# A four-layer kernel on one core: indirect transfers spread over the expert blocks, first expert weights copied by VectorE

## The chip, the cores and the metric

The kernel runs on one core of a Trainium2 chip. A core has a matrix engine, TensorE (PE in the profile; its weight loads are listed apart as PEld), VectorE (DVE), ScalarE (ACT), GpSimd (POOL) and SyncE (SP), each with an instruction queue of its own that runs in order. The engines wait for each other through semaphores. Transfers are carried by 16 DMA engines; here they are issued by SP and, where a list of row numbers steers them (indirect transfers), by POOL. The metric is device time in microseconds (us), the median of several runs. PE's clock has two levels, 2.4 and 1.2 GHz; the profile gives the granted clock as a share of the upper one.

## What is computed

Four layers act on x of shape (2, 1024, 128), called batch 0 and batch 1 below. Each layer is `x = x + s(norm(x)) * silu(f(norm(x)))` with another pair of s and f. The change lies in layer 1: s is a Mamba-like recurrence, and f a mixture of experts, of which each token uses two of eight:

```python
normed = hidden_states * rsqrt(var + 1e-08) * norm_weight
shared = maximum(normed @ sw1 + sb1, 0.0) @ sw2 + sb2
probs = sigmoid(flat @ router_w.T)
scores, idx = top_k(probs, 2)                   # 2 of E = 8 experts per token
w = scores / (sum(scores, axis=-1, keepdims=True) + 1e-06)
h = maximum(einsum('td,edh->teh', flat, ew1) + eb1, 0.0)   # ew1: (8, 128, 512)
eo = einsum('teh,eho->teo', h, ew2) + eb2                  # ew2: (8, 512, 128)
routed = einsum('teo,te->to', eo, comb)         # comb: w at the two experts, else 0
return shared + routed
```

## The kernel before

**Expert blocks.** The kernel computes only the two chosen experts per token. The tokens of a batch are sorted by expert into a table in HBM, `slots_in`, of 23 blocks of 128 rows (`NBLK`), each block of one expert; the two batches make 46 blocks (k = 0 to 45). Blocks are loaded in groups of four (q = 0 to 11, six per batch). For each block PE does two products: `first(k)` multiplies the block with the expert's first weights (128x512, four matmuls into two PSUM banks, `hb`), and `second(k)` the result with its second weights. Between them DVE (line 2096, a pair of instructions, milestone `hidb`) and ACT add the bias and clip at zero, one bank each. PE's order in step k is `first(k)`, then `second(k - 2)`, then what is interleaved there. The banks for `first` come from a ring of four ("quick"), two per block, which interleaved products use too; a product waits until its bank has been read.

**What is interleaved.** The table `BESIDE` names for each k the pieces of other work that every engine advances by one step behind its own part of block k: F1 is batch 1's norm and routing, M the Mamba recurrence (M1.0: batch 1, first half), S the shared expert, C1 the weights of the experts turned, G0 the gathers of batch 0, T0 the tail of batch 0 (weighing the gathered rows, transposes on PE, the new x), N0 the entry of layer 2 for batch 0 (norm and gates). `FIRST` orders the work ahead of block 0.

**Who moves what.** POOL scatters the normalized token rows into `slots_in` (line 2448: 16 indirect transfers per batch, eight row groups times two experts per token), batch 0 ahead of the blocks and batch 1 in one run in F1's last step, k = 9. SP loads each group's rows back (line 470), in sorted order. SP also loads each block's first weights from HBM (line 485, 256 KB, into a ring of four): it waits until block k - 4 no longer needs the place, reads the expert's number into a register (line 483) and issues the transfer at that offset. The second weights stay in SBUF, and PE reads the expert's number itself (line 745). DVE evicts a finished group (line 2106), and POOL stores it in `slots_out` (line 2482). Then POOL gathers each token's two rows (line 2471, 16 per batch): batch 0's in the steps G0, all before step 28; batch 1's later, between instructions of layer 2. POOL also does a product for Mamba (line 2461, two instructions per half). DVE weighs the gathered rows in lines 2040 and 2043.

**Layer 3.** Its packed weights (`w3t`, 1840.5 KB, and `w_out3`) are loaded at the start. The first that uses them is the routing product of `entry3`, in batch 0's second half of layer 2.

Every matmul is recorded at line 544, and every ScalarE activation at line 1157.

Of the kernel before, what the change touches and what calls it, by code (L numbers as in the profile page):

```python
# [27 lines left out]
P = 128  # L28
# [36 lines left out]
def blocks_in(g, c):  # L65
# [91 lines left out]
def four_layers(nc, known, x_in, cf, cb, p0, s0, p1, b1, s1, eb2, ew1, ew2, p2, bg, p3, wout3, out):  # L157

    everything = {}
    with ExitStack() as ctx:  # L160
# [37 lines left out]
        sum3 = sb("sum3", [P, 3, C * NE], BF16)  # L198
        sum_r = sb("sum_r", [P, C * NE])
        sum_t = sb("sum_t", [3 * C * NE, P], BF16)  # L200
        w3t = sb("w3", [P, columns(PACK3)[1]])
        w_out3 = sb("w_out3", [DK, D])
# [192 lines left out]
        first_in = [sem(f"first_in_{i}") for i in range(4)]  # L395
# [26 lines left out]
        with nc.Block() as block:  # L422
# [18 lines left out]
            def _(sp):  # L441
# [3 lines left out]
                for name, pieces in (  # L445
# [5 lines left out]
                        ("experts", ((w_ew2[:].rearrange("p (e j d) -> p e j d", e=E1, j=HJ), ew2),))):  # L451
# [6 lines left out]
                for name, pieces in (("two", ((w2t[:], p2), (constb[:], cb))),  # L458
                                     ("three", ((w3t[:], p3), (w_out3[:], wout3)))):
                    for dst, src in pieces:  # L460
                        sp.dma_start(dst, src).then_inc(ready[name], 16)
# [12 lines left out]
                for k in range(B * NBLK):  # L474
                    n = k // NBLK
                    if k % NBLK == 0:
                        sp.wait_ge(*at_of(n, "block_e"))
                        if n:
                            load_rows(n * NSB)
                            load_rows(n * NSB + 1)  # L480
                    if k >= 4:
                        sp.wait_ge(*at_of(0, "hb", k - 4, 1))
                    e = nc.values_load(block_e[0:1, n, k % NBLK:k % NBLK + 1], engines=[mybir.EngineType.SP], min_val=0,
# [3 lines left out]
                    if k == 3:  # L487
                        load_rows(0)
                        load_rows(1)
                    for q in range(B * NSB):  # L490
                        if q % NSB >= 2 and k == blocks_of(q)[0] - 2:
                            load_rows(q)
# [2121 lines left out]
```

## Time and profile before

| | us |
|---|---|
| three runs | 709.21, 709.4, 716.84 |
| median | 709.4 |
| the profiled execution | 716.98 |
| its span, first to last instruction | 715.2 |

Busy shares of the span: PE 90%, DVE 61%, ACT 51%, POOL 28%. The expert blocks start at 118.9 us. All rows shown further down come from the profiled execution. In a timeline, instructions of one line and form that follow each other are merged into one row: start, length, engine, line, operation, output and inputs, their number, and in brackets the idle time before the row with what ended it. A matmul of fp32 is two instructions, so a block's half of four matmuls is x8 in a row, and the pair of line 2096 is x2.

### The profile page before, as it was taken

What the parts mean: (1) busy time and instruction counts of PE and PEld (TensorE: products, weight loads), DVE (VectorE), ACT (ScalarE), POOL (GpSimd) and SP (SyncE); (2) the same over time, 40 slices, a digit from 0 to 9 for tenths busy, and PEclk for the clock granted to TensorE, in tenths of its full rate; (3) what the DMA queues carried; (4) which work ended last, traced back from release to release, by engine and by line L of the source; (5) the groups of instructions that cost most, each with busy time, mean ns of one, the idle gap of its engine ahead of it and who ended that gap; (6) DMA issues with size and microseconds to landing.
All of it is one profiled execution on the core that took longest, in us unless ns stands there. A gap on an engine that the chain in (4) does not pass through costs nothing. (4 is left out here: it accounts for less than half of the span.)

```text
span 715.2 us, 12248 instructions
## 1 busy us (share of the span) xinstructions
PE 646.2 (90%) x4114; PEld 411.4 (58%) x4114; DVE 434.5 (61%) x940; ACT 365.2 (51%) x845; POOL 197.4 (28%) x194
## 2 busy tenths in 40 slices
PE   6999899999998999889988998898979988899896
PEld 2785434797766666556656544453656666544353
DVE  1837665574349256745867587656865676666654
ACT  4412685536674524576477343452576478353331
POOL 2000075036272006645557000000147136300000
PEclk9957999999999999979999999999999999999999
DMA  8900031265544211000000000000000000000000
GB/s 312 350 1 0 0 100 62 89 188 176 169 135 141 71 45 35 23 0 2 23 9 2 0 1 0 16 0 16 2 0 3 1 1 2 0 1 0 16 1 15
DMA packets 24044, 35.95 MB, mean 50 GB/s; under 512 B 2792, under 2 KB 14800, under 8 KB 23472
## 3 DMA queue, kind: packets, MB, share of 16 engines
q1 hardware_dynamic: 21008, 27.95, 11.8%
q0 software_dynamic: 2976, 7.21, 3.5%
q8 instruction: 35, 0.57, 0.3%
q14 instruction: 25, 0.20, 0.1%
HBM read 25.98 MB, written 9.18 MB: 49 GB/s over the span
## 5 line engine op out<-in xcount | busy, mean ns | idle before, releaser
L1157 ACT ACTIVATE arena<-bank 128x512 f32<-128x512 f32 (+8 forms) x224 | 125.6, 565 | 135.0 <-PE bank L544 62.3
L544 PE MATMUL bank<-arena,w 128*64 128x128 f32 (+2 forms) x528 | 147.1, 427 | 7.5 <-ACT arena L1157 6.6
L1157 ACT ACTIVATE arena<-bank,arena 128x128 f32<-128x128 f32 (+1 forms) x244 | 87.8, 386 | 95.3 <-PE bank L544 49.6
L544 PE MATMUL bank<-arena 64*128 64x256 f32 (+8 forms) x832 | 117.8, 344 | 2.3 <-ACT arena L1157 2.1
L544 PEld LDWEIGHTS bank<-arena 64*128 64x128 f32 (+4 forms) x832 | 78.5, 179 | 31.5 <-issue 14.6
L544 PE MATMUL bank<-xn_b,w 128*128 128x512 f32 (+1 forms) x192 | 92.0, 603 | 4.9 <-DVE arena L2358 3.5
L544 PEld LDWEIGHTS bank<-arena,w 128*128 128x128 f32 (+1 forms) x528 | 62.1, 165 | 44.6 <-issue 28.5
L544 PE MATMUL bank<-arena,work 128*128 128x128 f32 x624 | 81.9, 278 | 4.9 <-DVE arena L2096 2.7
L544 PEld LDWEIGHTS bank<-arena,work 128*128 128x128 f32 x624 | 75.6, 192 | 15.7 <-issue 14.2
L2518 POOL TENSOR_TENSOR arena<-arena,g2s 128x512 f32<-128x512 f32 x16 | 16.9, 1059 | 156.2 <-ACT work L1157 110.9
L2448 POOL DMA_INDIRECT slots_in<-arena x32 | 33.8, 1055 | 94.9 <-ACT arena L1157 86.5
L544 PEld LDWEIGHTS bank<-xn_b,w 128*128 128x128 f32 (+1 forms) x192 | 34.8, 191 | 42.9 <-issue 29.2
L2358 DVE SCALAR_TENSOR_TENSOR arena<-arena,bank 128x512 f32<-128x512 f32 x36 | 24.7, 687 | 43.5 <-ACT arena L1157 43.2
L544 PE MATMUL bank<-w_ew,arena 128*128 x368 | 49.1, 277 | 0.3 <-issue 0.2
L2536 POOL TENSOR_TENSOR arena<-arena 128x512 f32<-128x512 f32 x32 | 33.3, 1040 | 51.7 <-DVE arena L2255 48.6
L544 PEld LDWEIGHTS bank<-w_ew,arena 128*128 128x128 f32 x368 | 44.8, 192 | 1.1 <-issue 0.9
L2544 POOL TENSOR_TENSOR arena<-arena,const 128x512 f32<-128x512 f32 x32 | 40.6, 1268 | 3.9 <-PE bank L544 3.9
L544 PE MATMUL bank<-w,xn_a 128*32 128x256 f32 (+3 forms) x576 | 40.7, 383 | 0.3 <-DVE arena L1790 0.3
L2242 DVE COPY_PREDICATED bank<-const,bank 128x512 f32<-128x512 uint32 x32 | 22.3, 696 | 27.4 <-PE bank L544 26.9
L2096 DVE TENSOR_SCALAR arena<-bank,arena 128x128 f32<-128x128 f32 x92 | 27.6, 343 | 17.9 <-PE bank L544 17.8
L2471 POOL DMA_INDIRECT work<-slots_out,arena x32 | 34.3, 1070 | 10.9 <-issue 7.3
L911 PE MATMUL bank<-const,arena 128*128 128x128 f32 x128 | 21.3, 291 | 15.9 <-POOL arena L2536 13.7
(223 smaller groups left out, 893.6 us busy)
## 6 DMA issues: line engine op xcount, KB each, us to landing
work<-in_ew SPq DMA_DIRECT2D x46, 256.0 KB, 3.0
slots_in<-work SPq DMA_DIRECT2D x2, 1472.0 KB, 17.6
arena<-slots_in SPq DMA_DIRECT2D x10, 256.0 KB, 3.9
slots_out<-arena POOLq DMA_DIRECT2D x10, 256.0 KB, 2.8
w_ew<-in_ew SPq DMA_DIRECT2D x1, 2048.0 KB, 11.8
w<-in_p SPq DMA_DIRECT2D x1, 1840.5 KB, 10.1
w<-in_p SPq DMA_DIRECT2D x1, 1297.0 KB, 10.4
w<-in_p SPq DMA_DIRECT2D x1, 1092.0 KB
```

Source lines behind the costliest of these rows:

```text
L544: return nc.tensor.matmul(o, lhsT, rhs, start=start, stop=stop, skip_group_check=True)
L911: i = nc.tensor.transpose(o[:, k * P:(k + 1) * P], prob[:, m % 3, k], ident[:])
L1157: return nc.scalar.activation(o, i, f, bias=bias, scale=scale, **kw)
L2096: v.tensor_scalar(hidb[:, k % 3, j], psum("hb", k, 0)[:, cs(j)], bias[:, k // NBLK, k % NBLK, j:j + 1], 0.0, ALU.add, ALU.max).then_inc(*s ...
L2242: v.copy_predicated(both[:, :, 1], older.rearrange("p (a k) -> p a k", a=1).to_broadcast([P, 4, L * NE]), both[:, :, 0]).then_inc(*step())
L2358: v.scalar_tensor_tensor(h3[:, i % 2], tg3[:, i % 2], 1.0, psum("gate3", g, k)[:], ALU.add, ALU.mult).then_inc(*step("hg3", g, k))
L2448: pool.indirect_dma_start(slots_in[n], bass.IndirectOffsetOnAxis(dest[:, n, k, c:c + 1], 0), tok[:, c], None).then_inc(scattered[n], 16)
L2471: pool.indirect_dma_start(fetched[:, c, k], None, slots_out[n], bass.IndirectOffsetOnAxis(dest[:, n, k, c:c + 1], 0)).then_inc(fetched_sem ...
L2518: nc.gpsimd.tensor_tensor(mix[:, c % 2, 1], grown[:, c % 2, :, :, 1:L + 1].rearrange("p e b t -> p b e t"), g2s[:, c * 16:(c + 1) * 16].re ...
L2536: nc.gpsimd.tensor_tensor(prob[:, m % 3], prob[:, m % 3], smx[:, m % 4, 8:12].rearrange("p (a b) -> p a b", b=1).to_broadcast([P, 4, L * N ...
L2544: nc.gpsimd.tensor_tensor(pt0[:, n % 2].rearrange("p k (j q) -> p (k j) q", q=L), raw[:, n % 3].rearrange("p k (j q) -> p (k j) q", q=L), ...
```

## The change

1. The first weights of all eight experts (`w_ew1`, 2 MB) are loaded once at the start, ahead of the second weights. SP's 46 loads are gone. DVE now reads the expert's number into a register and copies the 512 columns into the ring (`weights_in(k + 2)` at the head of step k, two of them ahead of block 0), and `first(k)` waits for this copy.
2. SP's queue holds only the loads of row groups in this stage.
3. Batch 1's scatters move from F1's last step to steps 12 to 19, two per step; batch 0's gathers from G0 to steps 26 to 33, two per step. Each waits (`paced`) for PE: the first of a step for the second half of `hb` of block k, the other for `second(k - 2)`.
4. In `BESIDE`, T0 moves from steps 31 to 35 to 31, 34, 35, 36 and 37, and N0 from 36, 37, 39, 41 and 42 to 38, 39, 40, 42 and 43.
5. To make room, layer 3's weights share the place of `w_ew1` and are loaded by SP after the last copy and the last gather of group 1 of both batches; three small tiles of layer 2's gates lie in layer 0's weights.

```diff
-          24: ("G0", "G0"), 25: ("G0", "G0"), 26: ("M1.1", "G0", "G0"), 27: ("M1.1", "G0", "G0"),
-          28: ("M1.0",), 29: ("M1.1",), 30: ("C1",), 31: ("T0",), 32: ("T0",), 33: ("M1.1", "T0"), 34: ("T0",),
-          35: ("T0",), 36: ("M1.0", "S1.0", "N0"), 37: ("S1.1", "N0"), 38: ("M1.1",), 39: ("S1.1", "N0"), 40: ("M1.0",),
-          41: ("S1.1", "N0"), 42: ("M1.1", "N0")}
+          26: ("M1.1",), 27: ("M1.1",),
+          28: ("M1.0",), 29: ("M1.1",), 30: ("C1",), 31: ("T0",), 33: ("M1.1",), 34: ("T0",),
+          35: ("T0",), 36: ("M1.0", "S1.0", "T0"), 37: ("S1.1", "T0"), 38: ("M1.1", "N0"), 39: ("S1.1", "N0"),
+          40: ("M1.0", "N0"), 41: ("S1.1",), 42: ("M1.1", "N0"), 43: ("N0",)}
+SCATTER, GATHER = range(12, 20), range(26, 34)
...
-        w3t = sb("w3", [P, columns(PACK3)[1]])
-        w_out3 = sb("w_out3", [DK, D])
...
+        w_late = sb("w_late", [P, E1 * H1])
+        w_ew1 = w_late[:, 0:E1 * H1]
+        w3t = w_late[:, 0:columns(PACK3)[1]]
...
                 sp.wait_ge(ready["blank"], 16 * B)
-                for k in range(B * NBLK):
...
-                    if k >= 4:
-                        sp.wait_ge(*at_of(0, "hb", k - 4, 1))
-                    e = nc.values_load(block_e[0:1, n, k % NBLK:k % NBLK + 1], engines=[mybir.EngineType.SP], min_val=0,
-                                       max_val=(E1 - 1) * H1)
-                    sp.dma_start(ring1[:, k % 4], ew1.rearrange("p e h -> p (e h)")[:, bass.ds(e, H1)]).then_inc(
-                        first_in[k % 4], 16)
...
+                for q in range(B * NSB):
+                    load_rows(q)
+                sp.wait_ge(*at_of(0, "w1in", B * NBLK - 1))
+                sp.wait_ge(fetched_sem[1], 16 * 2 * C * B)
+                for dst, src in ((w3t, p3), (w_out3, wout3)):
+                    sp.dma_start(dst, src).then_inc(ready["three"], 16)
...
-                        pe.wait_ge(first_in[k % 4], 16 * (k // 4 + 1))
+                        pe.wait_ge(*at("w1in", k))
...
+                    def weights_in(k):
+                        if k % NBLK == 0:
+                            dve.wait_ge(*at_of(k // NBLK, "block_e"))
+                        if k >= 4:
+                            dve.wait_ge(*at("hb", k - 4, 1))
+                        e = nc.values_load(block_e[0:1, k // NBLK, k % NBLK:k % NBLK + 1], engines=[mybir.EngineType.DVE],
+                                           min_val=0, max_val=(E1 - 1) * H1)
+                        v.tensor_copy(ring1[:, k % 4], w_ew1[:, bass.ds(e, H1)]).then_inc(*step("w1in", k))
...
+                    for k in range(2):
+                        weights_in(k)
                     for k in range(B * NBLK + 2):
+                        if k + 2 < B * NBLK:
+                            weights_in(k + 2)
                         if k < B * NBLK:
                             block(k)
...
+                def paced(k, part):
+                    pool.wait_ge(*(at_of(0, "eo_k", k - 2) if part else at_of(0, "hb", k, 1)))
...
+                    if k in SCATTER:
+                        c = k - SCATTER[0]
...
+                        for part in range(2):
+                            paced(k, part)
+                            row_out(1, c, part)
+                    if k in GATHER:
+                        c = k - GATHER[0]
...
+                        for part in range(2):
+                            paced(k, part)
+                            row_back(0, c, part)
```

The order of DVE's queue around blocks 11 to 13, before (line 2096 is a block's pair, lines 1975 to 1984 are the end of batch 1's routing):

```order
L2096 TENSOR_SCALAR arena<-bank,arena 128x128 x2
L1975 TENSOR_TENSOR arena<-arena,w1b 128x736
L1979 TENSOR_REDUCE arena<-arena 128x92
L1981 TENSOR_TENSOR arena<-arena 128x64 x2
L1984 TENSOR_TENSOR arena<-arena 128x64
L2096 TENSOR_SCALAR arena<-bank,arena 128x128 x4
```

The same place in the changed kernel, up to the pair of block 12 (line 2093 is the pair, 1963 to 1972 are the routing, 2082 is the register load and 2084 the copy):

```order
L2093 TENSOR_SCALAR arena<-bank,arena 128x128 x2
L1963 TENSOR_TENSOR arena<-arena,w1b 128x736
L1967 TENSOR_REDUCE arena<-arena 128x92
L1969 TENSOR_TENSOR arena<-arena 128x64 x2
L1972 TENSOR_TENSOR arena<-arena 128x64
L2082 TENSOR_LOAD arena
L2082 ISA x2
L2084 ISA
L2084 COPY work<-w_late 128x512
L2093 TENSOR_SCALAR arena<-bank,arena 128x128 x2
```

A register load and a copy now stand ahead of every pair, behind whatever was interleaved in the step before.

POOL's queue from the scatters of batch 1 to the Mamba product ahead of batch 0's tail, before (2448 scatters, 2482 stores a group, 2461 the Mamba product, 2471 gathers):

```order
L2448 DMA slots_in<-arena 2944x128 x16
L2482 DMA slots_out<-arena 128x4x128 x2
L2461 TENSOR_TENSOR arena<-arena 128x512 x2
L2482 DMA slots_out<-arena 128x4x128
L2482 DMA slots_out<-arena 128x3x128
L2471 DMA work<-slots_out,arena 128x128 x16
L2482 DMA slots_out<-arena 128x4x128
L2461 TENSOR_TENSOR arena<-arena 128x512 x2
```

The same stretch in the changed kernel (2446 scatters, 2496 stores, 2477 the product, 2450 gathers):

```order
L2446 DMA slots_in<-arena 2944x128 x2
L2496 DMA slots_out<-arena 128x4x128
L2446 DMA slots_in<-arena 2944x128 x8
L2496 DMA slots_out<-arena 128x4x128
L2446 DMA slots_in<-arena 2944x128 x6
L2477 TENSOR_TENSOR arena<-arena 128x512 x2
L2496 DMA slots_out<-arena 128x4x128
L2496 DMA slots_out<-arena 128x3x128
L2450 DMA work<-slots_out,arena 128x128 x4
L2496 DMA slots_out<-arena 128x4x128
L2450 DMA work<-slots_out,arena 128x128 x2
L2477 TENSOR_TENSOR arena<-arena 128x512 x2
```

The second product stands behind six gathers instead of sixteen; ten more follow it.

## Rows read from the trace of the kernel before

**Rows 1.** Waits of PE, 116 to 272 us: total us, times, longest.

```profile
PE bank L699 <- DVE arena L2043: 2.8, 1, 2.8
PE bank L544 <- DVE arena L2096: 2.7, 3, 1.3
```

**Rows 2.** Timeline of PE: `first` of blocks 12, 14 and 15.

```profile
155.34 1.06 PE L544 MATMUL bank<-arena,work 128*128 128x128 f32 x8
...
159.34 1.06 PE L544 MATMUL bank<-arena,work 128*128 128x128 f32 x8
...
161.13 1.06 PE L544 MATMUL bank<-arena,work 128*128 128x128 f32 x8
```

**Rows 3.** Timeline of DVE, 120 to 175 us.

```profile
148.40 0.61 DVE L2096 TENSOR_SCALAR arena<-bank,arena 128x128 f32<-128x128 f32 x2 [2.77 <-PE bank L544]
...
151.53 0.69 DVE L2106 COPY arena<-bank 128x512 f32<-128x512 f32 x1 [0.73 <-PE bank L544]
...
158.44 1.12 DVE L2096 TENSOR_SCALAR arena<-bank,arena 128x128 f32<-128x128 f32 x4
```

**Rows 4.** Groups of DVE instructions by form: busy us, mean ns.

```profile
L2139 DVE TENSOR_SCALAR arena<-arena 128x128 f32<-128x128 f32 x4 | 0.9, 222 | 0.1
...
L1743 DVE COPY arena<-w0s 32x297 f32<-32x297 f32 x2 | 0.5, 304 | 0.0
```

**Rows 5.** SP, lines 483 and 485: ns min/median/max, first and last start.

```profile
L483 SPq TENSOR_LOAD <-arena x46: 262/271/532, 94.7 to 254.1; - x46
...
L485 SPq DMA_DIRECT2D work<-in_ew x46: 332/333/357, 95.6 to 254.8; - x46
```

**Rows 6.** PE, line 745, in the same form, and `second(0)` in the timeline.

```profile
L745 PEldq TENSOR_LOAD <-arena x46: 297/302/788, 127.4 to 270.9; - x46
...
129.38 1.06 PE L544 MATMUL bank<-w_ew,arena 128*128 x8
```

**Rows 7.** Timeline of all engines, 85 to 130 us.

```profile
112.97 4.93 POOL L2461 TENSOR_TENSOR arena<-arena 128x512 f32<-128x512 f32 x4
...
113.78 5.20 DVE L2021 TENSOR_TENSOR_SCAN arena<-arena 64x512 f32<-64x512 f32 x1 [1.06 <-ACT arena L1157]
...
118.93 1.13 PE L544 MATMUL bank<-arena,work 128*128 128x128 f32 x8 [0.73 <-issue]
```

**Rows 8.** Timeline of all engines, 184 to 226 us.

```profile
211.46 0.75 DVE L2011 SCALAR_TENSOR_TENSOR arena<-bank,half,arena 128x512 f32<-128x512 f32 x1 [6.09 <-ACT arena L1157]
...
212.87 1.13 PE L544 MATMUL bank<-arena,work 128*128 128x128 f32 x8 [1.26 <-DVE arena L2096]
...
215.02 4.41 DVE L2043 SCALAR_TENSOR_TENSOR arena<-work,arena 128x128 f32<-128x128 f32 x4
...
216.46 2.56 POOL L2461 TENSOR_TENSOR arena<-arena 128x512 f32<-128x512 f32 x2
...
219.48 0.66 PE L699 MATMUL bank<-const,arena 128*128 128x128 f32 x4 [2.80 <-DVE arena L2043]
```

**Rows 9.** Last scatter, SP's row load, PE's transposes, and the page's row-load line.

```profile
173.49 0.97 POOL L2448 DMA_INDIRECT slots_in<-arena  x1 [0.30 <-issue]
...
175.79 0.98 SPq L470 DMA_DIRECT2D arena<-slots_in  x2
...
181.01 0.66 PE L725 MATMUL bank<-const,arena 128*128 128x128 f32 x4
...
arena<-slots_in SPq DMA_DIRECT2D x10, 256.0 KB, 3.9
```

**Rows 10.** Last gather, layer 3's routing product, and the page's line of its weights.

```profile
359.12 0.94 POOL L2471 DMA_INDIRECT work<-slots_out,arena  x1 [0.30 <-issue]
...
369.89 0.96 PE L544 MATMUL bank<-w,xn_b 128*128 128x16 f32 x8
...
w<-in_p SPq DMA_DIRECT2D x1, 1840.5 KB, 10.1
```

**Rows 11.** Windows: length, busy (instructions) per engine, PEclk, DMA share, GB/s.

```profile
300.00:320.00 20.00, 16.55 (x100) 11.15 (x98) 8.67 (x17) 15.04 (x55) 8.56 (x8) 0.74 0.00 0
```

More of the change, by code:

```diff
@@ L197, in four_layers @@
         w_bg = sb("w_bg", [P, 32])
-        sum3 = sb("sum3", [P, 3, C * NE], BF16)
-        sum_r = sb("sum_r", [P, C * NE])
-        sum_t = sb("sum_t", [3 * C * NE, P], BF16)
-        w3t = sb("w3", [P, columns(PACK3)[1]])
-        w_out3 = sb("w_out3", [DK, D])
+        sum3 = w0t[:, 0:24].bitcast(BF16).rearrange("p (a k) -> p a k", a=3)
+        sum_r = w0t[:, 24:40]
+        sum_t = w0t[0:3 * C * NE, 40:104].bitcast(BF16)
+        w_late = sb("w_late", [P, E1 * H1])
+        w_ew1 = w_late[:, 0:E1 * H1]
+        w3t = w_late[:, 0:columns(PACK3)[1]]
+        w_out3 = w_late[0:DK, columns(PACK3)[1]:columns(PACK3)[1] + D]
         W0, S0, S1 = packed(w0t, PACK0), packed(w0s, SMALL0), packed(w1s, SMALL1)
@@ L394, in four_layers @@
         fetched_sem = [sem(f"fetched_{g}") for g in range(G)]
-        first_in = [sem(f"first_in_{i}") for i in range(4)]
         rows_in_sem = [sem(f"rows_in_{i}") for i in range(2)]
@@ L450, in _ @@
                         ("one", ((w1t[:], p1), (w_eb2, eb2))),
[L451 removed]
+                        ("experts", ((w_ew1.rearrange("p (e h) -> p e h", e=E1), ew1),
+                                     (w_ew2[:].rearrange("p (e j d) -> p e j d", e=E1, j=HJ), ew2)))):
                     for dst, src in pieces:
@@ L457, in _ @@
                                  work[:, 0:NBLK * P].rearrange("p (b d) -> p b d", d=P)).then_inc(ready["blank"], 16)
[L458 to L461, printed above, removed]
+                for dst, src in ((w2t[:], p2), (constb[:], cb)):
+                    sp.dma_start(dst, src).then_inc(ready["two"], 16)
                 def load_rows(q):
@@ L2437, in _, with row_out, row_back @@
                     nc.gpsimd.memset(tile, value).then_inc(*once.step(name))
+                def paced(k, part):
+                    pool.wait_ge(*(at_of(0, "eo_k", k - 2) if part else at_of(0, "hb", k, 1)))
+                def row_out(n, c, k):
+                    pool.indirect_dma_start(slots_in[n], bass.IndirectOffsetOnAxis(dest[:, n, k, c:c + 1], 0),
+                                            tok[:, c], None).then_inc(scattered[n], 16)
+                def row_back(n, c, k):
+                    pool.indirect_dma_start(fetched[:, c, k], None, slots_out[n],
+                                            bass.IndirectOffsetOnAxis(dest[:, n, k, c:c + 1], 0)).then_inc(
+                                                fetched_sem[c // C], 16)
                 def front():
@@ L2442, in front @@
                         yield
+                    if n:
+                        return
                     pool.wait_ge(ready["blank"], 16 * B)
@@ L2470, in gathered @@
                         for k in range(2):
-                            pool.indirect_dma_start(fetched[:, c, k], None, slots_out[n],
-                                                    bass.IndirectOffsetOnAxis(dest[:, n, k, c:c + 1], 0)).then_inc(
-                                                        fetched_sem[c // C], 16)
+                            row_back(n, c, k)
                         yield
@@ L2503, in _ @@
                         advance(name)
+                    if k in SCATTER:
+                        c = k - SCATTER[0]
+                        if c == 0:
+                            pool.wait_ge(*at_of(1, "dest"))
+                        pool.wait_ge(*at_of(1, "tok", c // C, "read"))
+                        for part in range(2):
[3 more added lines that the diff above has]
+                        c = k - GATHER[0]
+                        if c == 0:
+                            for i in range(2):
+                                pool.wait_ge(rows_out_sem[i], 16 * NSB // 2)
+                        for part in range(2):
+                            paced(k, part)
+                            row_back(0, c, part)
                 pool.wait_ge(ready["two"], 32)
```

19 lines of the change are left out of this document (4 added, 15 removed).

## The prediction

> **What bounds the kernel now.** The change lies between 118.9 us, where the first expert block starts, and about 272 us, where layer 2 takes over. So the first view is the list of what TensorE (PE) waited for in 116 to 272 us [rows 1]: 2.8 us for VectorE (DVE) line 2043, and 2.7 us in three waits for DVE line 2096. No wait for a DMA is in it: the 46 weight loads that the change removes were never late. PE is the bound of this stage, and what the change can give there is little more than these 5.5 us, 0.8% of the time.
>
> The timeline tells how tight the other engine is. Where nothing else is interleaved, a block takes PE 1.79 us (159.34 to 161.13) [rows 2]; DVE's own work in it is one pair of line 2096, 0.6 us. Where batch 1's routing is interleaved (139 to 158 us) DVE idles 2.77 and 0.73 us, and hardly otherwise; at 158.44 the pairs of blocks 12 and 13 run back to back, the first of them 2.6 us after its matmul half was done (155.34 plus 0.45) [rows 2, 3]. Block 14 begins at 159.34 and needs the bank that this pair empties (four quick banks, two per block). Its half of the 1.12 us is over at about 158.78, so 0.56 us of reserve is left. The added DVE work must get through this place.
>
> **The change, part by part.**
>
> *46 weight loads leave SP.* Gain 0: PE waited for none. In their place one 2 MB load stands at the start and layer 3's 1.84 MB leave it, so the start moves about as much as before.
>
> *46 copies go to DVE, two blocks ahead of use.* A copy of 128x512 from SBUF to SBUF is not in the trace. Single-input rows there: 128 columns 222 ns, 297 columns 304 ns [rows 4], a slope of 0.485 ns a column; carried to 512 columns that is 304 + 215 x 0.485 = 0.41 us. Lower bound: the 0.30 us of 297 columns; upper bound: the two-input 128x512 row, 0.75 us (211.46) [rows 8]. I take 0.4, since the shape is nearest to the 297 columns. With it comes a register load by DVE. SP pays for the same sequence 0.9 us from the start of the load (94.7) to the start of the DMA (95.6) [rows 5]. On PE the first load stands at 127.4 and the matmul that uses it at 129.38, with PE full in between: its sequencer runs ahead of its array [rows 6]. So the exposed part, call it e, lies between 0 and 0.9 us. On DVE a chain step waits for its predecessor's end, and only the last instruction ahead of the load can cover it, 0.2 to 0.7 us of work. I take e = 0.5 in the routing stretch, and 0.3 in bare blocks, behind a pair of 0.6 us.
>
> Bare blocks then need 0.6 + 0.3 + 0.4 us of DVE, and some 0.17 for a fourth of an eviction: 1.47 against PE's 1.79. Hidden by DVE's idle time. If that cover is gone (the load all exposed) it is 2.07: 0.28 over.
>
> Routing stretch: ahead of the pair of block 8 stand four copies (at the heads of blocks 5 to 8): 4 x 0.9 = 3.6 us against 2.77 of idle, 0.8 late. Four more until block 12: 3.6 less 0.73 of idle. Together 3.7 us late, less the reserve of 0.56: PE waits **3.1 us**. With e = 0 it is 0.3, with e = 0.9 it is 6.4.
>
> First block: DVE's scan that starts at 113.78 ends at 118.98 [rows 7], and copy 0 stands behind it; its register load can run under the scan. 118.98 + 0.4 is 119.4, where block 0 began at 118.93: **+0.5** (0.4 to 1.6).
>
> Block 31: PE waited 1.26 us for the pair of block 30 (row 212.87), because DVE stood at a Mamba step until ScalarE released it at 211.46 [rows 8]. Now copy 32 comes between that step and the pair. The step's 0.75 us cover most of the load: **+0.5** (0.4 to 1.6).
>
> *Batch 0's gathers, spread and paced.* Before, 16 of them hold POOL and push its product of line 2461 to 216.46. DVE's line 2043 begins at 215.02, takes 4.41 us for 4, and PE waits 2.80 us for it (row 219.48) [rows 8]. That DVE and POOL shut each other out is seen at 113.78 too: one scan lasts 5.20 us, under 4.93 us of the same POOL line [rows 7]. After the change the product is POOL's at block 29, ahead of the tail's step at block 31, and PE's transposes come two blocks later, at 34: **-2.8**. What is late next is the fetched data: gather 3 is issued behind the product, its second half at about 213.7, and lands 2.3 us after its issue (the last scatter, at 173.49, lets SP start at 175.79 [rows 9]): 216.0, where DVE would want it at 215.4. That is 0.6 us of DVE with two blocks of cover: 0.
>
> *Batch 1's scatters, spread over blocks 12 to 19.* The last goes out at about 174.4, behind block 19's first product and the other half's DMA. 2.3 us more and SP's row load starts at 176.7; 3.9 us more and the rows are in at 180.6. PE's transpose wants them at 181.01 [rows 9]. 0; bound +0.8, since POOL needs 0.97 us and 0.3 of issue for each, and two per bare block are more than 1.79.
>
> *Tail and entry moved later.* The rest of layer 2's gates moves from block 42 to 43, in front of the pairs of blocks 44 and 45 instead of 43 and 44. One of PE's three waits for line 2096 is there, 2.7 - 1.26 at most. 0, between -1 and +1.
>
> *Layer 3's weights, loaded late.* They now wait for the last gather, issued at 359.12, landed 2.3 us later at 361.4. PE uses them at 369.89 [rows 10], 8.5 us on. At the start the same 1840 KB took 10.1 us [rows 10], with half a dozen other loads queued around them; now the queue is empty. I take it as in time, 0; bound +2 (10.1, and the small load behind).
>
> Sum: 0.5 + 3.1 + 0.5 - 2.8 = +1.3 us on the profiled execution's 716.98: 718.3. That execution is 7.6 us above the median of the three runs (709.21, 709.4, 716.84), so it had the level of the slowest. On the median the sum is 710.7; I say **711**.
>
> DVE's copies now meet POOL's indirect transfers. No row shows a one-input DVE instruction of this size beside one; that the two engines shut each other out is shown for POOL's products only [rows 7]. The Trainium skill (SBUF — State Buffer, "Who interferes with whom") says that a VectorE copy can take the port pair it shares with GpSimd, and that the one that comes second is blocked for the whole instruction. For the products the trace agrees (5.20 us for one scan); by that rule the sum would be about 3 us higher, 714.
>
> **The rivals.**
>
> *A, slower: DVE becomes the bound of the expert blocks.* Place: the in-order DVE queue, where each block's register load and copy stand ahead of the pair that frees PE's bank. It decides once a bare block needs more than 1.79 us of DVE, that is from e = 0.62, or at e = 0.3 when each copy waits 0.32 us for a POOL transfer (one is 0.97 us long, two per block in blocks 12 to 19 and 26 to 33). Price: 6.4 in the routing stretch; ten bare blocks at 0.28 are 2.8; where copies wait half a transfer in blocks 12 to 16, 5 x 0.5 = 2.5; 1.6 at block 31, 1.6 at the start, 1 at the end; less 2.8: +13, so 722. For it: SP's 0.9 us [rows 5] and the reserve of 0.56. Against: PE's sequencer hides the same load [rows 6]. 0.28.
>
> *B, a little faster: nothing of DVE shows,* and the tail's wait and a third of the rest vanish: -3.7, so 706. For it: the slope of rows 4, and DVE's idle 1.2 us of 1.79 in bare blocks. Against: the small reserve at block 14. 0.14.
>
> *C, faster by more than 1%: the clock.* From 300 to 320 us the mean granted clock is 0.74 [rows 11], so PE ran for about half of these 20 us at the lower of its two levels, 1.2 GHz; the stretch lies outside the changed stage. Work moved in time could miss it: some 4 to 5 us, with B 701. Nothing in the change aims there. 0.06.
>
> *D, layer 3's weights are late:* +2, so 713. 0.06.
>
> The forecast keeps 0.46.
>
> **How the numbers follow.** The measurement can tell about 1%, 7.1 us: below 702.3 is faster, above 716.5 slower. Faster: C, and a tail of B: 0.08. Slower: most of A (0.25), and the forecast's upper end with e near 0.9 (0.05): 0.30. Same: 0.62. The range from 704 to 722 leaves out C and half of A, 0.2. The forecast's own range is 706 to 716.
>
> **What would show it.** Each copy near 0.4 us, and its distance from the instruction ahead gives e. PE's waits should hold one of about 3 us at blocks 12 to 14, none for the tail's line 2043, and about 1.8 us at block 31. DVE's idle time in bare blocks should shrink to some 0.3 us; if it is 0 and PE's blocks are longer than 1.79 us, A is right. A wait of PE at layer 3's first routing matmul means D. I am wrong if DVE's pairs are on time after block 12, or if copies are stretched beyond 0.75 us.

## The result, and the profile after

The changed kernel takes 738.3 us in the median of 10 runs (734.66 to 747.65), the kernel before 714.7 in 10 runs beside it. The ratio is 1.037 (95% interval 1.032 to 1.043): slower, and above the range of the prediction. Some executions of every kernel here were granted less clock and took some per cent longer: the ratios below are meant to leave these out, but 1.032 for layer 3's weights loaded early agrees with three such runs (734.55 to 740.11 us) and not with its other two, 721.99 and 727.69 us. The profiled execution took 730.27 us, its span 728.5, against 716.98 and 715.2 before.

The first view is again the list of what PE waited for, here from 110 to 280 us (total us, times, longest):

```profile
PE bank L532 <- DVE arena L2093: 5.9, 6, 2.0
PE bank L687 <- DVE arena L2031: 5.0, 1, 5.0
PE bank L713 <- DMA arena<-slots_in: 2.0, 1, 2.0
PE bank L532 <- DVE work L2084: 1.1, 1, 1.1
```

Line 2093 is the pair (2.7 us in [rows 1]), 2031 the end of a weighing in the tail (line 2043 there, 2.8 us), 713 the transposes of a row group, 2084 the copy. The waits for the pairs have grown. The 2.8 us were for the weighing of the first half of batch 0; that wait is gone, and the 5.0 us are for the second half's, which PE did not wait for before. New are the waits for row groups and for the first copy.

Three points of PE's timeline cut both executions into pieces: the start of block 0, the end of the last `second`, and the start of layer 3's routing product.

| piece | before | after | difference |
|---|---|---|---|
| start to block 0 | 118.93 | 112.16 | -6.8 |
| block 0 to the last `second` | 154.1 | 166.0 | +11.9 |
| from there to layer 3's routing product | 96.9 | 104.7 | +7.8 |
| from there to the end | 345.3 | 345.7 | +0.4 |

The rows where the last `second` ends, before and after:

```profile
271.86 1.15 PE L544 MATMUL bank<-w_ew,arena 128*128 x8 [0.22 <-issue]
```

```profile
275.29 2.84 PE L532 MATMUL bank<-w_ew,arena 128*128 x24
```

The first piece can't be put down to the change: kernels that share the changed kernel's start began block 0 anywhere from 111.9 to 126.6 us in the profiles below, and one that shares the start of the kernel before began it at 123.1. It goes with the clock that PE was granted on the way (mean 0.65 from 40 to 60 us before, 0.98 after). So the change costs 20.1 us in this pair, in two places. The second of them lies 90 us behind the expert blocks.

**Inside the expert blocks.** PE's timeline, the rows that begin with a wait of 0.9 us or more:

```profile
112.16 1.16 PE L532 MATMUL bank<-arena,work 128*128 128x128 f32 x8 [1.14 <-DVE work L2084]
...
127.06 0.71 PE L532 MATMUL bank<-arena,work 128*128 128x128 f32 x4 [0.94 <-DVE arena L2093]
...
156.90 1.13 PE L532 MATMUL bank<-arena,work 128*128 128x128 f32 x8 [1.99 <-DVE arena L2093]
157.87 1.73 PE L532 MATMUL bank<-w_ew,arena 128*128 x8
159.39 1.92 PE L532 MATMUL bank<-arena,work 128*128 128x128 f32 x8
...
182.81 0.63 PE L713 MATMUL bank<-const,arena 128*128 128x128 f32 x4 [2.05 <-DMA arena<-slots_in]
...
215.34 1.13 PE L532 MATMUL bank<-arena,work 128*128 128x128 f32 x8 [1.82 <-DVE arena L2093]
...
231.61 1.12 PE L687 MATMUL bank<-const,arena 128*128 128x128 f32 x4 [5.03 <-DVE arena L2031]
232.52 1.91 PE L532 MATMUL bank<-arena,work 128*128 128x128 f32 x8
234.23 1.92 PE L532 MATMUL bank<-w_ew,arena 128*128 x8
```

All waits of the piece, added up from the timeline, are 14.1 us, against 6.5 before. The rest of the 11.9 us is, but for some 0.3, in the rows behind two of them: eight instructions take 1.06 us at full clock and 1.91 at half, and behind the waits of 1.99 and 5.03 us PE ran for some 3 and 6 us at half clock. From 220 to 240 us the granted clock averages 0.83.

The first half's weighing went as the prediction had it. DVE waited 0.64 us for its gathers, line 2031 took 1.14 us where line 2043 took 4.41 [rows 8], and PE's transposes have no wait:

```profile
217.31 0.96 DVE L2028 TENSOR_SCALAR arena<-work,arena 128x128 f32<-128x128 f32 x4 [0.64 <-DMA work<-slots_out,arena]
218.30 1.14 DVE L2031 SCALAR_TENSOR_TENSOR arena<-work,arena 128x128 f32<-128x128 f32 x4
```

```profile
224.20 0.60 PE L687 MATMUL bank<-const,arena 128*128 128x128 f32 x4
```

The wait of 5.03 us, for the second half, has its cause three engines away. DVE's and POOL's timelines:

```profile
229.51 0.88 DVE L2028 TENSOR_SCALAR arena<-work,arena 128x128 f32<-128x128 f32 x4 [4.13 <-DMA work<-slots_out,arena]
230.42 1.14 DVE L2031 SCALAR_TENSOR_TENSOR arena<-work,arena 128x128 f32<-128x128 f32 x4
```

```profile
200.69 1.15 POOL L2450 DMA_INDIRECT work<-slots_out,arena  x1 [0.30 <-issue]
205.73 0.80 POOL L2496 DMA_DIRECT2D slots_out<-arena  x1 [3.88 <-DVE arena L2103]
...
210.82 2.50 POOL L2477 TENSOR_TENSOR arena<-arena 128x512 f32<-128x512 f32 x2 [1.60 <-PE bank L532]
...
226.88 0.95 POOL L2450 DMA_INDIRECT work<-slots_out,arena  x1 [0.30 <-PE bank L532]
```

POOL idles before the store and the product, in the middle of the gathers, then works without a gap to the last one at 226.88. DVE, at the head of whose queue the weighing stands, has idled for it since 225.4 and starts at 229.51. Before, the last gather was issued at 214.67, ahead of the product at 216.46 [rows 8]:

```profile
214.67 0.95 POOL L2471 DMA_INDIRECT work<-slots_out,arena  x1 [0.30 <-issue]
```

The wait of 2.05 us for row groups has the same form. POOL's timeline, the first scatter, the store between them, and the last:

```profile
152.00 1.03 POOL L2446 DMA_INDIRECT slots_in<-arena  x1 [3.73 <-PE bank L532]
...
158.54 0.80 POOL L2496 DMA_DIRECT2D slots_out<-arena  x1 [3.93 <-DVE arena L2103]
...
177.73 0.97 POOL L2446 DMA_INDIRECT slots_in<-arena  x1 [0.30 <-issue]
```

Block 0 began 6.8 us earlier than before, yet the last scatter goes out 4.2 us later than in [rows 9].

The wait of 1.99 us, at block 14, comes from DVE's queue. The copies for blocks 13 to 15, and the idle time ahead of the first two:

```profile
151.36 0.43 DVE L2084 COPY work<-w_late 128x512 f32 x1 [0.30 <-issue]
...
155.81 0.43 DVE L2084 COPY work<-w_late 128x512 f32 x1 [0.61 <-issue]
...
156.70 0.43 DVE L2084 COPY work<-w_late 128x512 f32 x1
```

The pair of block 12, whose bank block 14 needs, stands behind the copy at 155.81.

**At the handover.** DVE's, SP's and PE's timelines where the second half of layer 2 begins:

```profile
366.63 1.28 DVE L2323 TENSOR_TENSOR xn_b<-xn_b,rs 128x512 f32<-128x512 f32 x1
374.82 0.70 DVE L2245 COPY_PREDICATED bank<-const,bank 128x512 f32<-128x512 uint32 x1 [6.91 <-DMA w_late<-in_wout]
```

```profile
366.87 0.34 SPq L480 DMA_DIRECT2D w_late<-in_p  x1
367.25 1.22 SPq L480 DMA_DIRECT2D w_late<-in_wout  x1
```

```profile
368.02 1.98 PE L532 MATMUL bank<-arena,w 128*128 128x512 f32 x4
377.93 2.08 PE L532 MATMUL bank<-arena 64*128 64x256 f32 x8 [7.92 <-ACT arena L1145]
379.94 1.11 PE L899 MATMUL bank<-const,arena 128*128 128x128 f32 x4
380.96 2.05 PE L532 MATMUL bank<-arena,w 128*128 128x512 f32 x2
382.80 1.22 PE L532 MATMUL bank<-w_late,xn_b 128*128 128x16 f32 x8
```

The instruction that the weights held up, line 2245, doesn't read them: it takes the maxima of layer 2's attention. But DVE's program has the wait for layer 3's weights at the head of that pass (line 2262), so its whole queue stood 6.9 us, ScalarE's exponentials behind it, and PE 7.92 us behind those. The three rows behind that wait took 2.08, 1.11 and 2.05 us at half clock; without the wait they take 1.13, 0.63 and 1.10 (first experiment below).

### The profile page after: what moved, and what is told of

It reads as the page before. It is cut to its first block and busy times, and to the rows that moved or that the text cites. A ratio compares the mean times of both kernels' runs of the same rounds, so it can differ in the third digit from the quotient of the medians.

```text
span 728.5 us, 12211 instructions
## 1 busy us (share of the span) xinstructions
PE 646.1 (89%) x4114; PEld 411.6 (57%) x4114; DVE 450.2 (62%) x986; ACT 365.8 (50%) x845; POOL 199.0 (27%) x194
## 5 line engine op out<-in xcount | busy, mean ns | idle before, releaser
L532 PE MATMUL bank<-arena 64*128 64x256 f32 (+8 forms) x832 | 114.3, 339 | 9.1 <-ACT arena L1145 8.9
L532 PE MATMUL bank<-arena,w 128*64 128x128 f32 (+3 forms) x456 | 107.6, 395 | 5.7 <-ACT arena L1145 5.7
L532 PEld LDWEIGHTS bank<-arena 64*128 64x128 f32 (+4 forms) x832 | 74.8, 174 | 38.1 <-ACT arena L1145 20.0
L532 PE MATMUL bank<-arena,work 128*128 128x128 f32 x624 | 85.0, 284 | 8.5 <-DVE arena L2093 5.9
L532 PEld LDWEIGHTS bank<-arena,work 128*128 128x128 f32 x624 | 78.3, 197 | 21.4 <-DVE arena L2093 9.7
L532 PE MATMUL bank<-xn_b,w_late 128*128 128x512 f32 x152 | 72.1, 597 | 3.5 <-DVE arena L2361 3.5
L532 PEld LDWEIGHTS bank<-arena,w 128*64 128x64 f32 (+1 forms) x456 | 51.2, 161 | 35.8 <-issue 24.5
L532 PE MATMUL bank<-arena,w_late 128*128 128x512 f32 (+1 forms) x80 | 43.8, 633 | 4.2 <-DVE arena L1867 1.7
L532 PEld LDWEIGHTS bank<-xn_b,w_late 128*128 128x128 f32 x152 | 27.9, 190 | 34.6 <-issue 23.2
L532 PEld LDWEIGHTS bank<-w_ew,arena 128*128 128x128 f32 x368 | 46.3, 198 | 0.8 <-issue 0.7
## 6 DMA issues: line engine op xcount, KB each, us to landing
w_late<-in_ew SPq DMA_DIRECT2D x1, 2048.0 KB, 12.5
```

What stands on the lines that cost most here:

```text
L532: return nc.tensor.matmul(o, lhsT, rhs, start=start, stop=stop, skip_group_check=True)
```

## The experiments

Ratios are to the kernel before on the same chip, with 95% intervals.

**Layer 3's weights.** Two ways to take the wait away: DVE asks for them later, or SP loads them earlier.

```diff
 def layer2_att(g, tail, following):
-                    if g:
-                        dve.wait_ge(ready["three"], 32)
...
 def route3(g):
                     after(("rt3", g))
+                    if g == 0:
+                        dve.wait_ge(ready["three"], 32)
```

> Changed kernel, but VectorE waits for layer 3's weights only ahead of its first instruction that reads them (route3's first addition) and no longer at the head of the attention pass of the second half of layer 2. Theory W (the 7.9 us that TensorE idles at 370 to 378 us come from this early wait in VectorE's queue, for weights that land at 374.8 us): VectorE's maxima start at about 368 as soon as the banks are there, its 6.9 us wait goes, and TensorE's own wait for the weights shows in its place, because its routing product would come at about 372 and the weights land at 374.8: some 2.8 us, with a shorter stretch at half clock behind it. So about 5 us less than the changed kernel, ratio to the kernel before about 1.030 in place of 1.037. Rival (the handover waits for something else, a transfer or ScalarE's tables, and VectorE's wait only stands beside it): no change, ratio 1.037, TensorE idles 7.9 us at the same place.

725.98 us where profiled, ratio 1.016 (1.006 to 1.026). From the last `second` to layer 3's routing product it takes 96.9 us, as in the kernel before. PE's timeline there:

```profile
374.94 1.13 PE L532 MATMUL bank<-arena 64*128 64x256 f32 x8 [1.06 <-ACT arena L1145]
376.37 0.63 PE L899 MATMUL bank<-const,arena 128*128 128x128 f32 x4 [0.30 <-POOL arena L2566]
377.97 1.10 PE L532 MATMUL bank<-arena,w 128*128 128x512 f32 x2 [0.97 <-ACT arena L1145]
378.90 0.96 PE L532 MATMUL bank<-w_late,xn_b 128*128 128x16 f32 x8
```

No wait of PE for the weights is left, not even the 2.8 us that I still expected: the routing product comes 7.0 us behind the product at 371.89 (368.02 in the changed kernel), not 4. So the load, late as it is, was just in time for PE (the later of its two transfers was issued at 371.2 and landed 7.2 us later, and PE loads the weights from 378.5); in the changed kernel it was late for a DVE instruction that has no use for it.

```diff
                 sp.wait_ge(*at_of(0, "w1in", B * NBLK - 1))
-                sp.wait_ge(fetched_sem[1], 16 * 2 * C * B)
```

> Changed kernel, but SyncE issues the loads of layer 3's weights right behind the last copy (about 270 us) and no longer behind the last gather of group 1 of batch 1 (364 us). Theory W: they are there 90 us ahead of need; VectorE's 6.9 us wait and TensorE's 7.9 us at 370 us go, and the half clock behind them: about 8 us less than the changed kernel (7 to 10), ratio to the kernel before about 1.026. Rival (the 1.84 MB only meet other transfers at 270 us: the stores and gathers of batch 1, so that a wait shows there): 3 us less at most, with a new wait of several us for gathered rows.

Profiled at 721.99 us, ratio 1.032 (1.023 to 1.041). The piece is 96.7 us, the wait is gone, and no wait for gathered rows appears: the rival is out. The ratio says less than the profile here, for the reason given with the result. The 721.99 and 727.69 us lie beside the 723.86 and 725.98 us of the later wait, and I read only that both take the handover's loss away.

**The tail.** In the first, only the steps of the gathers move:

```diff
-SCATTER, GATHER = range(12, 20), range(26, 34)
+SCATTER, GATHER = range(12, 20), range(24, 32)
```

> Changed kernel with batch 0's gathers in steps 24 to 31 in place of 26 to 33, everything else the same. Theory G (the tail's second weighing at step 34 waits for the last gather, which GpSimd issues at 226.9 us because the pacing left it idle for 8 us from 193 to 211): GpSimd closes these gaps, the last gather is issued near 220, VectorE's wait of 4.1 us and TensorE's 5.0 us at 226.6 go, and so does the stretch at half clock from 231.6 to 238, worth 3.3 us: about 8 us less than the changed kernel (6 to 9), ratio to the kernel before about 1.026. Rival (GpSimd's own rate, 1.27 us for each of 16 gathers, sets the end wherever they start): the last gather goes out at 225 or later and 3 us or less are won.

Ratio 1.018 (1.006 to 1.031). The profiled execution had a longer stretch at half clock at 120 to 140 us, so only its waits are read: that for line 2031 is 0.8 us, once, in place of 5.0, and POOL issues the gathers without the gap in their middle. Earlier gathers are enough to take the wait away; POOL's rate alone did not set their end.

In the second, the gap stays and PE works in it:

```diff
                         o = fresh("slow", "rt", g)
+                        if now[1] == 0 and g == 1:
+                            for _ in range(4):
+                                mm(o[:], W1["win"][:, cs(0)], W1["sw1"])
+                        pe.wait_ge(*at("acc", g))
```

> Changed kernel; ahead of the tail's second transposes, where TensorE idles for 5.0 us, it now does four extra products of 128x512 columns of fp32 (0.94 us each, 3.8 us) into the bank that the transposes overwrite. Theory K (TensorE runs at half clock from 231.6 to 238 us because it idled for 5.0 us before): the idle time falls to 1.3 us, the eight-instruction rows of block 35 take 1.06 us and not 1.91, and the stretch of 20 us around it is about 3 us shorter than in the changed kernel. Rival (the lower level has another cause, such as the load of the other engines or the time since the last change): the rows of block 35 take 1.9 us as before and nothing is won.

725.13 us in its one run. PE's timeline:

```profile
226.46 3.60 PE L532 MATMUL bank<-w 128*128 128x512 f32 x8
231.60 0.65 PE L690 MATMUL bank<-const,arena 128*128 128x128 f32 x4 [1.55 <-DVE arena L2034]
232.09 1.06 PE L532 MATMUL bank<-arena,work 128*128 128x128 f32 x8
232.99 1.06 PE L532 MATMUL bank<-w_ew,arena 128*128 x8
```

The transposes start at 231.60, to 0.01 us where they did, but block 36 (the expectation calls it 35) runs at full clock, and the product that ended at 242.11 in the changed kernel ends at 239.78. So in this pair it is the idle time, not something else at that moment, that brings the half clock; it cost 2.3 us beside the 5.0.

**Copies and scatters, one at a time.** The copies out, the transfers left spread (SP's loop of the kernel before put back):

```diff
-                        pe.wait_ge(*at("w1in", k))
+                        pe.wait_ge(first_in[k % 4], 16 * (k // 4 + 1))
...
-                        if k + 2 < B * NBLK:
-                            weights_in(k + 2)
```

> Changed kernel with spread transfers, but each block's first weights are loaded from HBM by SyncE again, as in the kernel before, and VectorE neither reads the expert's number nor copies. Theory C (the copies cost TensorE its waits for VectorE's line 2093: 3.9 us in blocks 3 to 14 and half a us more at block 31, with 1.7 us of half clock behind block 14; the rest of the loss comes from the transfers and from layer 3's weights): about 6 us less than the changed kernel, ratio to the kernel before about 1.028; TensorE's waits of 5.0 us at the tail, 2.0 us for row groups and 7.9 us at 370 us stay. Rival 1 (the copies on VectorE are the bound and nearly the whole loss): 12 us less, ratio 1.02 or lower, and the tail's wait goes too. Rival 2 (the copies are hidden): no change, ratio 1.037.

Ratio 1.035 (1.027 to 1.043), nearly that of the changed kernel. The expectation missed by how much is won, and the list of PE's waits from 100 to 430 us tells why:

```profile
PE bank L704 <- DVE arena L2048: 5.4, 1, 5.4
PE bank L730 <- DMA arena<-slots_in: 3.9, 1, 3.9
...
PE bank L549 <- DVE arena L2101: 1.8, 2, 1.3
```

The waits for the pairs fall from 5.9 to 1.8 us, as theory C has it. But PE, earlier at the next obstacle, waits 3.9 us for row groups in place of 2.0, and 5.4 at the tail. More time at half clock follows too: from the tail's second transposes to the next row group's it takes 12.5 us in place of 10.4. Block 0 to the last `second` takes 165.4 us, against 166.0. What the copies cost was hidden behind the late transfers: both hold PE up, and the later one decides.

```diff
-                    if n:
-                        return
                     pool.wait_ge(ready["blank"], 16 * B)
...
-SCATTER, GATHER = range(12, 20), range(26, 34)
+SCATTER, GATHER = range(0), range(26, 34)
```

> Changed kernel, but batch 1's scatters are issued in one run in F1's last step again, as in the kernel before; gathers, copies and layer 3's weights as in the changed kernel. Theory S (the 2.0 us that TensorE waits for row groups at 180.8 us, 2.3 to 3.5 in other runs, come from the pacing: each scatter costs GpSimd 1.27 us and two pairs are let go 5.2 us late): the last scatter ends some 5 us earlier within the stage, the wait for row groups goes, 2 to 3 us less than the changed kernel, with up to 1.7 us more where a half-clock stretch stood behind the wait: ratio to the kernel before about 1.033. Rival (GpSimd's rate alone sets the end, or VectorE's copies now collide with the run of transfers): the wait stays, or copies near 155 to 175 us grow beyond 0.7 us and TensorE's waits for line 2093 grow by 2 us or more.

Ratio 1.032 (1.022 to 1.041). The wait for row groups is gone and the waits for the pairs hardly grow (6.2 us); block 0 to the last `second` takes 163.5 us, 2.5 less. The total can't tell this from no gain.

The copies alone have the steps of the kernel before (the old `BESIDE`, scatters in F1, gathers in G0) and both edits on layer 3's weights:

```diff
-SCATTER, GATHER = range(12, 20), range(26, 34)
+SCATTER, GATHER = range(0), range(0)
...
+          24: ("G0", "G0"), 25: ("G0", "G0"), 26: ("M1.1", "G0", "G0"), 27: ("M1.1", "G0", "G0"),
...
-                sp.wait_ge(fetched_sem[1], 16 * 2 * C * B)
```

> The copies by VectorE alone: changed kernel with the kernel before's order of steps, scatters in one run and gathers in G0, and with layer 3's weights loaded right behind the last copy and waited for only where they are read. Theory C (the copies cost what TensorE waited for line 2093 in the changed kernel, 3.9 us in blocks 3 to 14 and 0.5 at block 31, 1 us at the first block, and 1.7 us of half clock behind block 14; all the rest of the loss is not theirs): about 5 us slower than the kernel before (3 to 8), ratio 1.007; the tail's wait for the second weighing is 2 to 4 us as before, none for row groups, none at 370 us. Rival (VectorE is the bound of the whole stage once it copies): 13 us slower, ratio 1.018, with waits for line 2093 all over blocks 15 to 45.

Ratio 1.013 (1.007 to 1.019), between the theory's upper end and the rival's 1.018. Waits from 110 to 300 us:

```profile
PE bank L531 <- DVE arena L2092: 9.2, 10, 2.0
PE bank L686 <- DVE arena L2030: 2.7, 1, 2.7
```

Of this profile and the next two the waits are read, and the rows behind them, but not the lengths. Those for the pairs are 6.5 us more than before, in ten places: four in blocks 3 to 14 (3.9 us, where it was 0.6 before) and six spread over blocks 15 to 45 (5.3 us, where it was 2.2 before). PE waits in ten blocks of 46, so VectorE is not the bound of the whole stage; the ratio alone, whose interval holds both forecasts, would not tell.

**Mended.** The gathers two steps earlier, the scatters in one run, both edits on layer 3's weights; copies and the later tail stay:

```diff
-SCATTER, GATHER = range(12, 20), range(26, 34)
+SCATTER, GATHER = range(0), range(24, 32)
...
-                sp.wait_ge(fetched_sem[1], 16 * 2 * C * B)
```

> Changed kernel with three things mended: batch 0's gathers in steps 24 to 31, batch 1's scatters in one run in F1's last step, and layer 3's weights loaded right behind the last copy and waited for only where they are read. Copies and the later tail stay. Theory (the loss is the sum of its waits and the half clock behind them): the changed kernel's profiled 730.3 less 7.9 and 1.5 at 370 us, less 4.2 and 3.3 at the tail, less 2.0 for row groups is 711.4; against the kernel before it has the copies' 5 us more and the tail's wait of 2.8 less: ratio 1.003, between 0.998 and 1.010. Rival (the copies make the stage bound by VectorE, so that a wait that is taken away comes back for line 2093): ratio 1.015 or more, with waits for line 2093 of 10 us and more in all.

Ratio 1.008 (1.001 to 1.015). The waits for the pairs are 6.4 us, those for rows and weights are gone, the tail's is 0.8. So three small edits give back most of the loss. From here, the copies are taken out, and SP's loop of the kernel before stands again (the 2 MB at the start are still loaded):

```diff
-                        pe.wait_ge(*at("w1in", k))
+                        pe.wait_ge(first_in[k % 4], 16 * (k // 4 + 1))
```

> The kernel with all three things mended (gathers in steps 24 to 31, scatters in one run, layer 3's weights early and waited for late), but each block's first weights are loaded from HBM by SyncE as in the kernel before: no register load and no copy on VectorE. Against the mended kernel with copies it shows what the copies cost once nothing else is late. Theory C (TensorE's waits for VectorE's pairs fall from 6.4 us to the 2 to 3 of the kernel before, its wait for the first copy of 1.2 us goes): 5 us less than the mended kernel with copies, ratio to the kernel before 0.996 to 1.000. Rival (the loads of 256 KB meet the spread gathers and the row loads, so that removing them was worth something): ratio 1.005 or more, with waits for transfers or for row groups.

707.84 us, ratio 0.993 (0.989 to 0.997): this one beats both kernels, the one before by 0.7%. The waits for pairs are 2.0 us. The mended kernel with copies stands 1.5% above it, more than the 5 us of the theory, though the two intervals leave room for little more than that. The waits explain 5.4 us (8.6 against 3.2 in all, from block 0 to the last `second`), and 1.7 us of half clock at block 14 are gone.

The same with copies, the copy put behind the pair:

```diff
-                        if k + 2 < B * NBLK:
-                            weights_in(k + 2)
                         if k < B * NBLK:
                             block(k)
+                        if k + 2 < B * NBLK:
+                            weights_in(k + 2)
```

> The mended kernel with copies, with one thing changed in VectorE's order: in step k the copy for block k + 2 stands behind the pair of block k and no longer ahead of it. Theory (it is the one copy ahead of the pair that TensorE sees, 0.4 us and the exposed part of the register load each time): the waits for the pairs fall from 6.4 us in 7 places to 3 to 4 us, block 31's from 1.7 to 1.2; 2 to 3 us less, ratio to the kernel before about 1.004. Rival (VectorE's total work in blocks 5 to 14 is what counts, not the order within a step): the waits stay above 5.5 us, ratio 1.008.

Ratio 1.000 (0.996 to 1.005). Waits from 110 to 300 us:

```profile
PE bank L531 <- DVE work L2083: 2.6, 2, 1.5
...
PE bank L531 <- DVE arena L2092: 1.8, 2, 1.3
PE bank L686 <- DVE arena L2030: 0.8, 1, 0.8
```

The pairs are as in the kernel before or better (2.7 us there); 1.5 us at block 14 are now for the copy itself. It is the order within a step that counted, more than the total: 6.4 and 1.2 became 1.8 and 2.6. The ratios of the two orders, 1.008 and 1.000, have intervals that overlap, so the waits carry this reading.

Last, the later tail alone, put into the kernel before:

```diff
-          28: ("M1.0",), 29: ("M1.1",), 30: ("C1",), 31: ("T0",), 32: ("T0",), 33: ("M1.1", "T0"), 34: ("T0",),
-          35: ("T0",), 36: ("M1.0", "S1.0", "N0"), 37: ("S1.1", "N0"), 38: ("M1.1",), 39: ("S1.1", "N0"), 40: ("M1.0",),
-          41: ("S1.1", "N0"), 42: ("M1.1", "N0")}
+          28: ("M1.0",), 29: ("M1.1",), 30: ("C1",), 31: ("T0",), 33: ("M1.1",), 34: ("T0",),
+          35: ("T0",), 36: ("M1.0", "S1.0", "T0"), 37: ("S1.1", "T0"), 38: ("M1.1", "N0"), 39: ("S1.1", "N0"),
+          40: ("M1.0", "N0"), 41: ("S1.1",), 42: ("M1.1", "N0"), 43: ("N0",)}
```

> The kernel before with one thing of the change: in the table of steps the tail of batch 0 (T0) stands at 31, 34, 35, 36 and 37 and the entry of layer 2 (N0) at 38, 39, 40, 42 and 43; loads, scatters and the gathers in G0 as before. Theory (the later tail alone brings the 2.8 us that the prediction gave it, since the gathers end at 215.6 us as before and the weighing has two blocks more): TensorE's wait for the second weighing falls from 2.8 us to below 1, no new wait: ratio 0.996 (0.992 to 1.0). Rival (the tail now stands before the pairs of blocks 36 to 38, beside Mamba and the shared expert, and its wait comes back there): ratio 1.000 or a little above, with 2 to 4 us of waits for VectorE's pairs in blocks 37 to 45.

Ratio 0.998 (0.994 to 1.001). PE's wait for the first half's weighing is gone, and 0.4 us are left for the second half's, as expected. DVE's line 2043 is still held up by POOL's product (4.18 us), and 0.86 us of PE now stand behind it for a pair, while the 0.92 us for a pair at the end of the stage are gone. The total does not tell it from no change.

## Why the prediction was wrong

Its terms against the profiled pair, half clock where the rows show it:

| step of the prediction | forecast | measured |
|---|---|---|
| a copy, per instruction | 0.4 (0.30 to 0.75) | 0.435 mean of 46 |
| first block | +0.5 | +0.4 (wait 1.14, was 0.73) |
| routing stretch, blocks 7 to 14 | +3.1 | +2.9 of waits (and +0.4 at block 3), +1.7 of half clock |
| block 31 | +0.5 | +0.6 (1.82, was 1.26) |
| tail's wait for the first weighing | -2.8 | -2.8 |
| tail's wait for the second weighing | not followed | +5.0, +2.3 of half clock |
| scatters | 0, bound +0.8 | +2.0 |
| tail and entry moved | 0 (-1 to +1) | -1.1 |
| layer 3's weights | 0, bound +2 | +7.8 (5.5 of idle time, the rest half clock) |

The group of copies on the profile's list of DVE:

```profile
L2084 DVE COPY work<-w_late 128x512 f32 x46 | 19.9, 435 | 5.0 <-PE bank L532 2.1 <-issue 1.8
```

- **Right: what was costed from rows of DVE's queue.** The slope from two narrower rows gave the copy to 6% (0.41 us), the idle time ahead of it was 0.3 to 0.6 us in the routing stretch where 0.5 was taken, and the waits that it brings in blocks 0 to 14 and at 31 came out as added up. The tail's first weighing came out too, to 0.1 us of DVE's wait for gather 3. POOL's transfers cost the copies little: 46 x 0.41 is 18.9 us, and they took 19.9. The 3 us that the sum would have been higher by the Trainium skill (SBUF — State Buffer, "Who interferes with whom") did not come.
- **Failed: "Layer 3's weights, loaded late ... I take it as in time, 0".** The time of the load was good: 7.0 and 7.5 us to landing, in 8.5 us of room. The consumer was wrong. I took the first reader, PE's routing product; but the first to wait is DVE, in a queue that runs in order, 7 us ahead of any use. By the kernel before's own trace DVE's pass began at 362.8 us, 1.4 us behind my landing of the last gather:

```profile
362.82 0.70 DVE L2242 COPY_PREDICATED bank<-const,bank 128x512 f32<-128x512 uint32 x1
```

  Rival D named the cause with 2 us and 6%, but looked for the wait at PE's routing product, where there is none; it was 7.8, and both edits that removed it gave that piece back to 0.2 us.
- **Failed: "Batch 0's gathers, spread and paced".** I costed gather 3, the last that the first weighing needs. The second weighing stands at step 34 and needs gather 7, issued at step 33: that was never followed to its end. The -2.8 came, but +5.0 and 2.3 of half clock came with it. The gathers two steps earlier took 4.2 us of the wait away.
- **Mis-sized: the scatters.** The chain was as described, but the last went out at 177.7 and not 174.4, though block 0 began 6.8 us earlier: POOL stood 3.9 us behind the first two, for a group that it had to store, and at 1.27 us for each of the other 14 it can't make that up.
- **Missing: the clock behind a wait.** The forecast counted a wait as its length. Three of the waits had a tail at half clock: 1.7 us at block 14, 2.3 in the tail, and some 2 at the handover. For the one in the tail it is shown by filling the wait, for the one at the handover by taking it away. The one at block 14 is read from its rows alone, and the same wait of 1.99 us in the kernel where DVE waits later has none.

Rival A's 722 was the nearest to the result, but for another reason: by the rows about 6 us were VectorE's (0.4, 3.3, 1.7 and 0.6), and with the rest mended the order of two instructions took some 4 of them away. The measured terms account for 19 of the 20.1 us of the profiled pair, beside what lies ahead of block 0. The medians lie 23.6 us apart; of the other runs only the span and the mean granted clock are known (0.942 to 0.965 in the changed kernel, up to 0.981 in the kernel before), so where their last 3 to 4 us went stays open.

## What to carry to other kernels

When a load is made later, don't look for the first instruction that reads it but for the first in any queue that waits for it: everything behind it there is late too, and moving that wait is an edit of a few lines. When transfers are spread, follow the last of them, and all that it stands behind on its queue, to the consumer that waits for all. A gain on one engine can be hidden by another that is late at the same place, so mend the waits one by one before judging an idea: here two parts of the change look bad together, and half of one of them (the spread gathers, early enough) belongs to the fastest kernel of the study. That they gain anything there beyond the later tail alone is not shown: 0.993 (0.989 to 0.997) and 0.998 (0.994 to 1.001) overlap.

## What the runs showed of the hardware

- A wait of TensorE can cost more than its length: behind 5.0 us idle its rows took 1.91 us and not 1.06 for some 6 us, and with 3.6 us of throw-away products in the gap they did not. Shorter waits were not alike: behind 1.99 us at block 14 it ran at half clock in the changed kernel, and behind 1.99 us at the same block it stayed at full clock where only DVE's later wait differs. With the scatters in one run it stayed at full clock behind 1.96 us there, and ran at half clock behind 1.96 us with all three things mended.
- VectorE's register load and a copy at an offset in a register cost 0.3 to 0.6 us beyond the copy when work with little in front of it stands before: the idle times ahead of the copies (0.30 for block 13, 0.61 for block 14). Behind a pair it mostly vanished, as for block 15.
- Single-input copies of 128x512 next to POOL's indirect transfers took 0.39 to 0.69 us, in the mean 0.435: no mutual exclusion like that of DVE's scan with POOL's product [rows 7] is seen.
